# Attention inside an eight-core network: row-leading DRAM scratch, another overlay of buffers, one row copy on VectorE, scores between the turned tiles

## The chip, the cores and the metric

One Trainium2 chip, all 8 cores of it; the same program runs on each, on its own inputs. The time is device microseconds of the slowest core for one execution of the whole program. TensorE's clock has the levels 1.2 and 2.4 GHz; the profile gives it as the granted share, 0.50 or 1.00.

## What is computed

Two layers of a network for an input of 2 x 1,024 x 128. The change is in the first piece alone, a self-attention with 16 heads of 8 channels whose scores are multiplied by a decay over the distance, after a modulated layer norm:

```python
q = (x @ Wq.T + bq).reshape(B, T, H, hd)
k = (x @ Wk.T + bk).reshape(B, T, H, hd)
v = (x @ Wv.T + bv).reshape(B, T, H, hd)
scores = jnp.einsum('bqhd,bkhd->bhqk', q, k) * scale
lag = jnp.abs(idx[:, None] - idx[None, :])
scores = scores * jnp.exp(-alpha * lag * DT)
attn = jax.nn.softmax(scores, axis=-1)
out = jnp.einsum('bhqk,bkhd->bqhd', attn, v).reshape(B, T, D)
```

A gated feed-forward layer with experts, a state-space mixer and a second layer with experts follow. A core has one of the two inputs and hands back 256 of its 1,024 tokens. The attention is done for all 16 heads and 1,024 queries on every core.

## The kernel before

**Data.** `head_projections` makes queries and keys in float32 and splits each into three bfloat16 parts (`NPART = 3`), so that a product of 8 of the 9 pairs of parts has float32's accuracy. The split values lie in `t.plain` with (pair of heads, channel, head) on the partitions. To stack the parts on TensorE's rows they go through DRAM: `store_plain` writes them to `q_parts` and `k_parts`, and `load_queries` and `load_keys` read them back, each part repeated up to three times, onto 24, 24 and 16 neighbouring partitions (one such load for queries of 24 rows, 96 KB). A second set, the folded one, has the decay multiplied into queries and keys (`t.prod`, its parts `t.parts`); it serves the key blocks off the diagonal, where the decay is a product of a factor of the query and one of the key. It goes the same way with `store_folded` and `load_folded`, into `t.qf` and `t.kf`, behind three rows at the head of each half (`LINE = 3`).

**Order of the loads.** Pairs 0 and 1 (group 0) are stored first (`slice(0, 2)`: 32 rows) on SyncE's queue; pairs 2 to 7 (96 rows) later, the plain ones on ScalarE's queue, the folded ones on SyncE's. GpSimd issues the first keys, SyncE the first queries. `load_folded` of group 0 goes out on SyncE (`e = 0`) and ScalarE (`e = 1`), after `folded_stored` says that the small stores have landed. Groups 1 to 3 are loaded by SyncE, group 1 after all stores.

**The pipeline.** There are 128 units: one head, one block of 128 queries, all 1,024 keys. Four heads are a group, and eight units (4 heads x 2 query blocks) a chunk, 16 chunks in all. For unit k:
- TensorE `scores(k)` (L928): the exact scores into one of two banks.
- VectorE (L1051): times decay, into `t.held[c % 2]`, with the row's maximum into `t.rowmax`. Before unit 8, the first that writes `held[1]`, it waits for `folded_stored` in full.
- GpSimd `lower(k)` (L862): subtracts the maximum from the two diagonal key blocks; after eight units `lines(c)` makes three bfloat16 rows of the negated maxima.

Ten units later (`LAG = 10`) come the weights, one key block b of the chunk for each unit. Blocks 0 and 1 are on the diagonal and are turned (`turn`, L941, eight 128x128 transposes each); with block 0 the rows of the maxima are turned too (`turn_lines`, L951). ScalarE takes them out of PSUM into the three head rows of `t.qf` (`put_lines`, L1072, two copies, for partitions 0 to 2 and 64 to 66). Blocks 2 to 7 are computed by `across` (L973) from `t.kf` and `t.qf`, with the maxima as three of the 51 rows of a half. ScalarE takes every block's two tiles through the exponential (`exps`, L1062), and two units later TensorE multiplies by the values (`values`, L998). The tiles between TensorE and ScalarE are a ring of three: a tile is filled again once `emptied` counts it. After the eighth block ScalarE saves the sums (`save`, L1078).

TensorE's program is written out by one loop:

```python
if 0 <= k - LAG < UNITS:
    weights(k - LAG)
if k + AHEAD < UNITS:
    scores(k + AHEAD)
if 0 <= k - LAG - BEHIND:
    values(k - LAG - BEHIND)
```

**Overlay.** All of these tiles are cut from one `attention_arena` by `attention_tiles`. Before, `prod`, `parts` and `plain` lie one behind another over `qf`, `held[1]`, the second plain tile and `probsT`.

## Time and profile before

| | |
|---|---|
| median of 3 runs | 669.05 us (667.39 to 670.76) |
| profiled execution | 669.29 us, the slowest core's span 667.5 us (core 6) |
| cores' spans | 661.3 to 667.5 us, mean granted clock 0.789 to 0.801 |
| busy: TensorE, VectorE, ScalarE, GpSimd | 468.4, 417.2, 371.1, 249.6 us |
| DMA | 29.20 MB, mean 44 GB/s |

The profile is of one execution, core 6 in all rows. PE is TensorE's matmuls, PEld its weight loads, DVE VectorE, ACT ScalarE, POOL GpSimd, SPq and ACTq the queues on which SyncE and ScalarE issue DMAs. A window's DMA share is the mean busy share of 16 DMA engines.

### The profile page before, as it was taken

What the parts mean: (1) busy time and instruction counts of PE and PEld (TensorE: products, weight loads), DVE (VectorE), ACT (ScalarE), POOL (GpSimd) and SP (SyncE); (2) the same over time, 40 slices, a digit from 0 to 9 for tenths busy, and PEclk for the clock granted to TensorE, in tenths of its full rate; (3) what the DMA queues carried; (4) which work ended last, traced back from release to release, by engine and by line L of the source; (5) the groups of instructions that cost most, each with busy time, mean ns of one, the idle gap of its engine ahead of it and who ended that gap; (6) DMA issues with size and microseconds to landing.
All of it is one profiled execution on the core that took longest, in us unless ns stands there. A gap on an engine that the chain in (4) does not pass through costs nothing. (4 is left out here: it accounts for less than half of the span.)

```text
span 667.5 us, 8925 instructions; the slowest of 8 cores (661.3 to 667.5 us)
## 1 busy us (share of the span) xinstructions
PE 468.4 (70%) x2952; PEld 233.0 (35%) x2952; DVE 417.2 (63%) x850; ACT 371.1 (56%) x646; POOL 249.6 (37%) x390
## 2 busy tenths in 40 slices
PE   3603000699999999997549978996986537776698
PEld 2400000344434343434316655633543111111476
DVE  3685000688888888823654658455666989997432
ACT  4560000489989899895532323306736758775542
POOL 3456100366566665664001126000230248886100
PEclk9955555699999999998558996995995855555599
DMA  8122153151332410000000000000007000000000
GB/s 258 64 87 101 46 121 136 58 107 66 86 87 72 102 46 1 2 1 1 0 0 1 0 0 1 1 0 0 1 0 289 1 0 0 1 0 0 1 0 9
DMA packets 7350, 29.20 MB, mean 44 GB/s; under 512 B 1896, under 2 KB 2792, under 8 KB 6536
## 3 DMA queue, kind: packets, MB, share of 16 engines
q1 hardware_dynamic: 5281, 26.04, 12.7%
q10 hardware_dynamic: 1063, 2.06, 1.3%
q0 software_dynamic: 960, 0.53, 0.3%
q8 instruction: 24, 0.39, 0.2%
q14 instruction: 22, 0.18, 0.1%
HBM read 23.38 MB, written 5.24 MB: 43 GB/s over the span
## 5 line engine op out<-in xcount | busy, mean ns | idle before, releaser
L1051 DVE CUSTOM_DVE_ANT_0 attention_arena<-bank,attention_arena 128x1024 f32<-128x1024 f32 x128 | 149.8, 1222 | 87.0 <-DMA k_folded<-attention_arena 53.5
L1062 ACT ACTIVATE attention_arena<-bank 128x512 f32<-128x512 f32 x256 | 139.3, 596 | 89.4 <-PE bank L941 80.5
L862 POOL TENSOR_TENSOR attention_arena<-attention_arena 128x256 f32<-128x256 f32 x128 | 77.1, 613 | 116.1 <-DVE attention_arena L1051 115.4
L928 PE MATMUL bank<-attention_arena 64*128 64x512 bf16 x256 | 51.8, 404 | 90.0 <-DVE attention_arena L1051 58.3
L998 PE MATMUL bank<-attention_arena 128*32 128x256 f32 x1024 | 81.6, 391 | 0.5 <-ACT raw L1078 0.3
L928 PEld LDWEIGHTS bank<-attention_arena 64*128 64x128 bf16 x256 | 12.5, 95 | 101.6 <-DVE attention_arena L1051 65.2
L2266 POOL TENSOR_TENSOR mixer_arena<-mixer_arena 128x1024 f32<-128x1024 f32 x16 | 37.5, 2347 | 21.1 <-ACT mixer_arena L2209 21.1
L973 PE MATMUL bank<-attention_arena 51*128 51x256 bf16 x384 | 37.8, 275 | 4.7 <-POOL attention_arena L894 2.6
L2220 ACT ACTIVATE bank<-mixer_arena 128x1024 f32<-128x1024 f32 x32 | 35.7, 1115 | 8.3 <-DVE mixer_arena L2250 8.3
L2182 PE MATMUL bank<-mixer_arena,ident 128*128 128x512 f32 x32 | 33.2, 1141 | 8.1 <-POOL mixer_arena L2275 8.0
L1800 POOL TENSOR_TENSOR scaled_low<-ffn_tile,scaled_high 128x512 fp32r<-128x512 f32 x8 | 10.3, 1290 | 75.8 <-ACT scaled_high L1861 75.8
L941 PE MATMUL bank<-ident,attention_arena 128*128 128x128 f32 x256 | 36.7, 289 | 0.0
L2173 PE MATMUL bank<-mixer_arena,sel_n 96*128 96x512 bf16 x32 | 16.5, 620 | 24.7 <-DVE mixer_arena L2232 13.6
L941 PEld LDWEIGHTS bank<-ident,attention_arena 128*128 128x128 f32 x256 | 28.8, 146 | 13.2 <-ACT attention_arena L1062 12.8
L998 PEld LDWEIGHTS bank<-attention_arena 128*32 128x32 f32 x1024 | 20.3, 108 | 37.5 <-ACT attention_arena L1062 24.9
L2244 DVE CUSTOM_DVE_ANT_0 mixer_arena<-bank,mixer_arena 128x768 f32<-128x768 f32 x32 | 29.4, 955 | 2.5 <-POOL mixer_arena L2266 0.2
L973 PEld LDWEIGHTS bank<-attention_arena 51*128 51x128 bf16 x384 | 11.2, 94 | 46.3 <-ACT attention_arena L1062 39.3
L1584 ACT ACTIVATE scaled_n_high<-ffn_tile 128x512 fp32r<-128x512 f32 x16 | 10.1, 632 | 28.5 <-DVE ffn_tile L1556 28.5
L1125 POOL TENSOR_TENSOR w_low<-ffn_tile,w_high 128x1024 fp32r<-128x1024 f32 x2 | 4.8, 2400 | 53.0 <-ACT w_high L1118 53.0
L1556 DVE TENSOR_TENSOR ffn_tile<-ffn_n,bank 128x512 f32<-128x512 f32 x16 | 10.9, 688 | 19.7 <-PE bank L1475 19.7
L2443 ACT ACTIVATE ex_tmp<-bank,late 128x256 f32<-128x256 f32 x36 | 15.1, 469 | 14.6 <-PE bank L2399 14.4
L2209 ACT ACTIVATE mixer_arena<-bank 128x1024 f32<-128x1024 f32 x16 | 16.4, 1023 | 10.9 <-PE bank L2173 10.9
(369 smaller groups left out, 1007.3 us busy)
## 6 DMA issues: line engine op xcount, KB each, us to landing
late<-exp_w SPq DMA_DIRECT2D x1, 4694.5 KB, 16.3
ffn_tile<-ffn_w SPq DMA_DIRECT2D x1, 3072.0 KB, 17.7
attention_arena<-q_parts SPq DMA_DIRECT2D x32, 96.0 KB
attention_arena<-k_folded SPq DMA_DIRECT2D x7, 288.0 KB
k_folded<-attention_arena SPq DMA_DIRECT2D x3, 576.0 KB
attention_arena<-k_folded SPq DMA_DIRECT2D x7, 192.0 KB
attention_arena<-k_parts SPq DMA_DIRECT2D x12, 96.0 KB
att_tile<-att_w SPq DMA_DIRECT2D x1, 1037.0 KB, 8.2
```

What stands on the lines that cost most here:

```text
L862: nc.gpsimd.tensor_tensor(own(k), own(k), t.rowmax[:, k % 32:k % 32 + 1].broadcast_to([P, 2 * P]), ALU.subtract).then_inc(z.lowered, 1)
L928: mm = nc.tensor.matmul(score[k % 2][:, h * SUP:(h + 1) * SUP], t.q[g % 2][rows, e, u % 2, i * P:(i + 1) * P], t.k[g % 2][rows, e, u % 2, ...
L941: mm = nc.tensor.transpose(tile[:, (2 * q + i) * P:(2 * q + i + 1) * P], own(k)[:, s * P:(s + 1) * P], m.ident[:, :])
L973: mm = nc.tensor.matmul(tiles[tile_of(b, e) % 3][:, q * 2 * P:(q + 1) * 2 * P], t.kf[rows, g % 2, q, keys:keys + P], t.qf[rows, g % 2, q, ...
L998: mm = nc.tensor.matmul(pv[32 * h:32 * (h + 1), :], t.vstat[:, g % 2, j, h, :], t.probsT[:, b % PROBS, h // 2, h % 2, :], start=(s == 0), ...
L1051: nc.vector.tensor_tensor_reduce(weighted(k), score[k % 2][:, :], t.decay[:, start:start + T], 1.0, NEG, ALU.mult, ALU.max, t.rowmax[:, k ...
L1062: nc.scalar.activation(t.probsT[:, b % PROBS, e].rearrange("p q t -> p (q t)"), tiles[tile_of(b, e) % 3], ACT.Exp).then_inc(z.emptied, 1)
L2173: mm = nc.tensor.matmul(psB[:, a:c], t.sel[:, n, :], t.stack[:, a:c], start=True, stop=True)
L2182: nc.tensor.matmul(y, m.ident[:, :], t.g_read[:, n % 2, :, :].rearrange("p h t -> p (h t)"), start=False, stop=n == DS - 1, skip_group_che ...
L2220: nc.scalar.activation(dA[h][:, :], t.span[:, h, :], ACT.Exp, scale=t.A[:, h * DS + n:h * DS + n + 1]).then_inc(z.decayed, 1)
L2244: nc.vector.tensor_tensor_reduce(g, dA[h][:, 0:LEAD], g, 1.0, 0.0, ALU.mult, ALU.add, t.carry[:, at:at + 1]).then_inc(z.folded, 1)
L2266: nc.gpsimd.tensor_tensor(t.g[:, n % GB, 1, :], t.Bs[:, n % BB, :], t.u[:, 1, :], ALU.mult).then_inc(z.pool_driven, 1)
```

## The change

1. **Layout.** The four DRAM tensors have the channel ahead of the part, so a store's DRAM side begins with (pair, channel) rows and a load's with the 8 channels. `load_keys` now has three loads for each side, like `load_queries`, where it had two. Queries and keys are ordered (channel, part) within a copy on both sides, so products are summed in another order.
2. **Overlay.** `prod` lies over `held[1]`, `plain` over `qf`, `parts` over the second `kf`, the second plain tile and the second `vstat`. So VectorE's wait before unit 8 is for `third3` and no longer for `folded_stored`; `load_folded` of group 0 waits for `rest_stored` as well; GpSimd clears the second `kf` and `vstat` ahead of unit 24 instead of all at the start, and SyncE waits for that (`CLEARED`) before group 1's folded loads.
3. **Row copies.** VectorE makes the copy for partitions 64 to 66, ScalarE the other.
4. **Turn.** In TensorE's loop the scores come between: after block 0's two tiles and before its lines, and between the two tiles of block 1.
5. The semaphore for the turned bias is merged with that of the values.

```diff
-        m.q_parts = nc.dram_tensor("q_parts", [NH // 2, NPART, HD, 2, N], BF16).ap()
-        m.k_parts = nc.dram_tensor("k_parts", [NH // 2, 2, NPART, HD, 2, SUP], BF16).ap()
+        m.q_parts = nc.dram_tensor("q_parts", [NH // 2, HD, NPART, 2, N], BF16).ap()
+        m.k_parts = nc.dram_tensor("k_parts", [2, NH // 2, HD, NPART, 2, SUP], BF16).ap()
...
-        queue.dma_start(m.q_folded[pairs, a].rearrange("x d q t -> x (d q) t"), t.parts[rows, a, 0]).then_inc(m.folded_stored, 16)
+        queue.dma_start(m.q_folded[pairs, :, a].rearrange("x d q t -> (x d) q t"), t.parts[rows, a, 0]).then_inc(m.folded_stored, 16)
...
+def repeated(parts, a, n):
+    return parts[:, a].rearrange("d q t -> d (q t)").unsqueeze(1).broadcast_to([HD, n, parts.shape[2] * parts.shape[3]])
+
+def several(parts, n):
+    return parts[:, 0:n].rearrange("d a q t -> d a (q t)")
...
-        sp.dma_start(t.qf[rows, g % 2].rearrange("p q s t -> p (q s t)"),
-                     q[a].unsqueeze(0).broadcast_to([n, HD, 4 * SIDE])).then_inc(m.folded_loaded[e], 16)
-        sp.dma_start(t.kf[rows, g % 2].rearrange("p q c -> p (q c)"), keys[0:n * HD]).then_inc(m.folded_loaded[e], 16)
+        queue.dma_start(t.qf[rows, g % 2].rearrange("p q s t -> p (q s t)"),
+                        repeated(m.q_folded[2 * g + e], a, n)).then_inc(m.folded_loaded[e], 16)
+        queue.dma_start(t.kf[g % 2][rows].rearrange("p q c -> p (q c)"),
+                        several(m.k_folded[2 * g + e], n)).then_inc(m.folded_loaded[e], 16)
...
             sp.wait_ge(m.folded_stored, FOLDED_STORED)
+            sp.wait_ge(m.rest_stored, NPART * PART_STORED)
             load_folded(m, sp, t, 0, 0)
...
+                else:
+                    sp.wait_ge(z.v_ready, CLEARED)
                 for e in range(2):
                     sp.wait_ge(m.folded_loaded[e], FOLDED_LOADED * g)
                     load_folded(m, sp, t, g, e)
...
+                if k == 24:
+                    pool.wait_ge(m.folded_stored, 2 * FOLDED_STORED)
+                    nc.gpsimd.memset(t.kf1_pairs, TWO_ONES)
+                    nc.gpsimd.memset(t.vstat[1][:, :, :, :], 0.0).then_inc(z.v_ready, 1)
+                    pool.wait_ge(z.v_ready, CLEARED)
...
+            def rest_of_weights(b):
+                c, s = divmod(b, QB)
+                if s == 0:
+                    turn_lines(c)
+                elif s == 1:
+                    turn(b, 1, c, 1)
...
                 if k + AHEAD < UNITS:
                     scores(k + AHEAD)
+                if 0 <= k - LAG < UNITS:
+                    rest_of_weights(k - LAG)
...
                 if k == CHUNK:
-                    dve.wait_ge(m.folded_stored, 2 * FOLDED_STORED)
+                    dve.wait_ge(z.third3, 3)
...
+                if k >= LAG + 1 and (k - LAG - 1) % CHUNK == 0:
+                    put_lines((k - LAG - 1) // CHUNK)
+            put_lines(NCH - 1)
...
-                for e in range(2):
-                    rows = slice(KT * e, KT * e + LINE)
-                    ins = nc.scalar.activation(t.qf[rows, (c // 4) % 2, :, side, at:at + 2 * P],
-                                               tiles[lines_tile(c) % 3][rows, :].rearrange("p (q t) -> p q t", q=2), ACT.Copy)
-                ins.then_inc(z.emptied, 1)
+                nc.scalar.activation(lines_place(c, 0), lines_source(c, 0), ACT.Copy).then_inc(z.emptied, 1)
```

SyncE's queue from the last small stores of the folded parts through group 0's loads to the big stores, before (the sizes are those of the DRAM side of a store, of the tile side of a load):

```order
L705 DMA q_folded<-attention_arena 2x16x1536 [waits att_third3]
L707 DMA k_folded<-attention_arena 2x16x3072 [waits att_third3]
L748 DMA attention_arena<-q_folded 24x1x3072 [waits folded_stored]
L750 DMA attention_arena<-k_folded 24x6144
L748 DMA attention_arena<-q_folded 16x1x3072
L750 DMA attention_arena<-k_folded 16x6144
L748 DMA attention_arena<-q_folded 8x3072
L750 DMA attention_arena<-k_folded 8x6144
L705 DMA q_folded<-attention_arena 6x16x1536
L707 DMA k_folded<-attention_arena 6x16x3072
L705 DMA q_folded<-attention_arena 6x16x1536
L707 DMA k_folded<-attention_arena 6x16x3072
```

and with the change:

```order
L715 DMA q_folded<-attention_arena 16x2x1536 [waits att_third3]
L717 DMA k_folded<-attention_arena 16x2x3072 [waits att_third3]
L767 DMA attention_arena<-q_folded 24x1x3072 [waits rest_stored,folded_stored]
L769 DMA attention_arena<-k_folded 24x6144
L767 DMA attention_arena<-q_folded 16x1x3072
L769 DMA attention_arena<-k_folded 16x1x6144
L767 DMA attention_arena<-q_folded 8x3072
L769 DMA attention_arena<-k_folded 8x6144
L715 DMA q_folded<-attention_arena 48x2x1536
L717 DMA k_folded<-attention_arena 48x2x3072
L715 DMA q_folded<-attention_arena 48x2x1536
L717 DMA k_folded<-attention_arena 48x2x3072
```

The order is the same; the stores begin with 16 and 48 instead of 2 and 6, and the first load has one more wait.

TensorE at a turn, chunk 1, before: scores are L928, values L998, turned tiles L941, lines L951.

```order
L928 MATMUL bank<-attention_arena 128x512 x2
L998 MATMUL bank<-attention_arena 32x256 x4
L941 MATMUL bank<-ident,attention_arena 128x128 x8
L951 MATMUL bank<-ident,attention_arena 128x128 x4
L928 MATMUL bank<-attention_arena 128x512 x2
L998 MATMUL bank<-attention_arena 32x256 x4
L941 MATMUL bank<-ident,attention_arena 128x128 x8
L928 MATMUL bank<-attention_arena 128x512 x2
L998 MATMUL bank<-attention_arena 32x256 x4
```

and with the change, where scores are L965, values L1041, turned tiles L978, lines L988:

```order
L965 MATMUL bank<-attention_arena 128x512 x2
L1041 MATMUL bank<-attention_arena 32x256 x4
L978 MATMUL bank<-ident,attention_arena 128x128 x8
L965 MATMUL bank<-attention_arena 128x512 x2
L988 MATMUL bank<-ident,attention_arena 128x128 x4
L1041 MATMUL bank<-attention_arena 32x256 x4
L978 MATMUL bank<-ident,attention_arena 128x128 x4
L965 MATMUL bank<-attention_arena 128x512 x2
L978 MATMUL bank<-ident,attention_arena 128x128 x4
L1041 MATMUL bank<-attention_arena 32x256 x4
L1011 MATMUL bank<-attention_arena 128x256 x4
```

The scores moved ahead of the lines, and between the two tiles of the second turn; nothing was added.

## Rows read from the trace of the kernel before

**Rows 1.** Window: PE, PEld, DVE, ACT, POOL busy us (instructions); PE clock, DMA share, GB/s.
```profile
60.00:121.00 61.00, 4.10 (x16) 0.63 (x12) 7.34 (x13) 0.00 (x0) 5.28 (x15) 0.50 0.31 93
121.00:301.50 180.50, 174.08 (x1948) 76.06 (x1952) 140.35 (x240) 160.00 (x302) 110.96 (x284) 0.98 0.22 57
```

**Rows 2.** Who waited for whom, 60 to 320 us: total, times, longest.
```profile
PE bank L928 <- DVE attention_arena L1051: 58.3, 8, 54.1
...
DVE attention_arena L1051 <- DMA k_folded<-attention_arena: 53.5, 1, 53.5
```

**Rows 3.** Timeline from 35 to 129 us: start, length, engine, line; in brackets idle before.
```profile
35.22 8.71 SPq L725 DMA_DIRECT2D attention_arena<-q_parts  x12
...
36.60 0.17 DVE L306 TENSOR_SCALAR small<-small 128x16 f32<-128x16 f32 x1
...
46.01 10.23 POOL L858 TENSOR_TENSOR attention_arena<-attention_arena 128x1536 bf16<-128x1536 f32 x3 [1.93 <-ACT attention_arena L1092]
...
47.67 2.89 DVE L1037 TENSOR_SCALAR rowg<-rowg 128x16 f32<-128x16 f32 x1
...
56.27 2.13 SPq L707 DMA_DIRECT2D k_folded<-attention_arena  x1
...
81.39 0.72 SPq L748 DMA_DIRECT2D attention_arena<-q_folded  x1
...
120.62 1.23 DVE L1051 CUSTOM_DVE_ANT_0 attention_arena<-bank,attention_arena 128x1024 f32<-128x1024 f32 x1 [53.48 <-DMA k_folded<-attention_arena]
...
128.76 0.56 PE L973 MATMUL bank<-attention_arena 51*128 51x256 bf16 x4
```

**Rows 4.** Busy time in five windows, columns as in Rows 1.
```profile
8.00:18.00 10.00, 4.55 (x16) 3.29 (x17) 4.30 (x23) 4.99 (x11) 3.10 (x6) 1.00 0.91 316
60.00:80.00 20.00, 4.10 (x16) 0.63 (x12) 6.96 (x12) 0.00 (x0) 5.28 (x15) 0.50 0.15 58
84.00:92.00 8.00, 0.00 (x0) 0.00 (x0) 0.00 (x0) 0.00 (x0) 0.00 (x0) 0.50 0.74 118
104.00:112.00 8.00, 0.00 (x0) 0.00 (x0) 0.00 (x0) 0.00 (x0) 0.00 (x0) 0.50 0.38 154
138.00:148.00 10.00, 9.36 (x111) 3.90 (x108) 8.73 (x15) 8.71 (x17) 6.93 (x18) 1.00 0.69 118
```

**Rows 5.** DMA issues: tiles, queue, count, KB each, median us to landing.
```profile
k_folded<-attention_arena SPq DMA_DIRECT2D x3, 192.0 KB
...
attention_arena<-k_folded SPq DMA_DIRECT2D x7, 288.0 KB
...
attention_arena<-q_folded SPq DMA_DIRECT2D x7, 144.0 KB
...
out_channels<-xC SPq DMA_DIRECT2D x1, 128.0 KB, 1.7
```

**Rows 6.** VectorE groups by form, 20 to 305 us: count | busy, mean ns | idle before.
```profile
L1051 DVE CUSTOM_DVE_ANT_0 attention_arena<-bank,attention_arena 128x1024 f32<-128x1024 f32 x128 | 149.8, 1222 | 87.0 <-DMA k_folded<-attention_arena 53.5 <-PE bank L928 33.5
...
L679 DVE COPY attention_arena<-bank 128x512 f32<-128x512 f32 x2 | 1.3, 681 | 0.0
```

**Rows 7.** Timeline of one chunk of four heads' two query blocks.
```profile
202.91 1.09 PE L941 MATMUL bank<-ident,attention_arena 128*128 128x128 f32 x8
...
204.63 1.17 ACT L1072 ACTIVATE attention_arena<-bank 3x512 bf16<-3x512 f32 x2
...
206.96 0.39 PE L973 MATMUL bank<-attention_arena 51*128 51x256 bf16 x4
...
214.05 1.09 PE L941 MATMUL bank<-ident,attention_arena 128*128 128x128 f32 x8
```

**Rows 8.** Timeline of TensorE at the end of the attention.
```profile
299.74 0.39 PE L973 MATMUL bank<-attention_arena 51*128 51x256 bf16 x4 [0.18 <-ACT attention_arena L1062]
...
300.88 0.39 PE L973 MATMUL bank<-attention_arena 51*128 51x256 bf16 x4 [0.18 <-ACT attention_arena L1062]
```

**Rows 9.** Timeline: GpSimd's clearing of the value tile.
```profile
21.62 2.08 POOL L635 MEMSET attention_arena<- 128x2048 f32 x1
```

More of the change, by code:

```diff
@@ L524, in both_halves, with folded_keys, values @@
             tile[:, 4 * T:6 * T].rearrange("p (e q t) -> p e q t", e=2, q=2)
[L526 to L531 removed]
+    def folded_keys():
+        pairs = take(4 * SIDE)
+        return pairs, pairs.bitcast(BF16).rearrange("p (q c) -> p q c", q=2)
+    def values():
+        return take(QB * HG * 32).rearrange("p (k h c) -> p k h c", k=QB, h=HG)
+    held0 = take(2 * HELD).rearrange("p (i c) -> p i c", i=2)
+    plain0 = take(3 * T).bitcast(BF16)
+    t.kf0_pairs, kf0 = folded_keys()
+    vstat0 = values()
     t.vaug = take(NBLK * NH * (HD + 1)).rearrange("p (k h c) -> p k h c", k=NBLK, h=NH)
@@ L693, in store_plain @@
     rows = slice(2 * HD * pairs.start, 2 * HD * pairs.stop)
-    queue.dma_start(m.q_parts[pairs, a].rearrange("x d q t -> x (d q) t"), t.plain[rows, 0, a, :]).then_inc(stored, 16)
+    queue.dma_start(m.q_parts[pairs, :, a].rearrange("x d q t -> (x d) q t"), t.plain[rows, 0, a, :]).then_inc(stored, 16)
     for s in range(NSUP):
-        queue.dma_start(m.k_parts[pairs, s, a].rearrange("x d q t -> x (d q) t"),
+        queue.dma_start(m.k_parts[s, pairs, :, a].rearrange("x d q t -> (x d) q t"),
                         t.plain[rows, 1, a, s * SUP:(s + 1) * SUP]).then_inc(stored, 16)
@@ L720, in load_queries @@
+def load_queries(m, queue, t, g, e, loaded, parts=range(NPART)):
     for a in parts:
         n = NPART if a < NPART - 1 else NPART - 1
-        src = m.q_parts[2 * g + e, a].rearrange("d q t -> d (q t)").unsqueeze(0).broadcast_to([n, HD, 2 * T])
         for s in range(2):
             at = KT * s + a * NPART * HD
-            sp.dma_start(t.q[g % 2][at:at + n * HD, e, :, :].rearrange("p q t -> p (q t)"), src).then_inc(loaded[e], 16)
-def load_keys(m, sp, t, g, e, loaded):
-    third = (NPART - 1) * NPART * HD
-    for s in range(2):
-        k = m.k_parts[2 * g + e, s].rearrange("a d q t -> (a d) (q t)")
-        at = KT * s
-        out = t.k[g % 2][:, e, :, :].rearrange("p q t -> p (q t)")
-        sp.dma_start(out[at:at + third], k.unsqueeze(0).broadcast_to([NPART - 1, NPART * HD, 2 * SUP])).then_inc(loaded[e], 16)
-        sp.dma_start(out[at + third:at + STACK], k[0:(NPART - 1) * HD]).then_inc(loaded[e], 16)
@@ L739, in load_folded, with load_keys @@
-def load_folded(m, sp, t, g, e):
-    q, k = (parts[2 * g + e].rearrange("a d q t -> a d (q t)") for parts in (m.q_folded, m.k_folded))
-    keys = k.rearrange("a d c -> (a d) c")
+            queue.dma_start(t.q[g % 2][at:at + n * HD, e, :, :].rearrange("p q t -> p (q t)"),
+                            repeated(m.q_parts[2 * g + e], a, n)).then_inc(loaded[e], 16)
+def load_keys(m, queue, t, g, e, loaded):
+    for a in range(NPART):
+        n = NPART if a < NPART - 1 else NPART - 1
+        for s in range(2):
+            at = KT * s + a * NPART * HD
+            queue.dma_start(t.k[g % 2][at:at + n * HD, e, :, :].rearrange("p q t -> p (q t)"),
+                            several(m.k_parts[s, 2 * g + e], n)).then_inc(loaded[e], 16)
@@ L744, in load_folded @@
+def load_folded(m, queue, t, g, e):
     at = KT * e + LINE
@@ L780, in decayed_attention @@
     LAG, AHEAD, BEHIND = 10, 2, 2
-    DECAY, GATES = 1, 2
+    DECAY, GATES, CLEARED = 1, 2, 2
     CHUNK = 2 * HG
@@ L795, in decayed_attention, with lines_place, lines_source @@
         spread_before.append(spread_before[-1] + (2 if c % 4 in (1, 2) else 0))
+    def lines_place(c, e):
+        side = 1 if c % 4 == 0 else 0
+        at = (c % 4 - 1 + side) * 2 * P
+        return t.qf[KT * e:KT * e + LINE, (c // 4) % 2, :, side, at:at + 2 * P]
+    def lines_source(c, e):
+        return tiles[lines_tile(c) % 3][KT * e:KT * e + LINE, :].rearrange("p (q t) -> p q t", q=2)
     def weighted(k):
@@ L972, in across @@
                         rows = slice(KT * e, KT * e + FOLDED)
-                        mm = nc.tensor.matmul(tiles[tile_of(b, e) % 3][:, q * 2 * P:(q + 1) * 2 * P], t.kf[rows, g % 2, q, keys:keys + P],
+                        mm = nc.tensor.matmul(tiles[tile_of(b, e) % 3][:, q * 2 * P:(q + 1) * 2 * P], t.kf[g % 2][rows, q, keys:keys + P],
                                               t.qf[rows, g % 2, q, side, at:at + 2 * P], start=True, stop=True)
```

82 lines of the change are left out of this document (40 added, 42 removed).

## The prediction

> **What bounds the kernel now.** I read the run by stages first. From 60 to 121 us core 6 computes almost nothing: VectorE 7.34 us, ScalarE 0, GpSimd 5.28. From 121 to 301.5 us, the rest of the attention, TensorE is busy 174.08 of 180.5 us and ScalarE 160.00 [rows 1]; the code behind it is left alone by the change. The table of waits names the hole: VectorE stands 53.5 us behind the transfers from the arena into `k_folded`, and TensorE 54.1 us behind VectorE [rows 2]. It is the wait in front of unit 8 (`k == CHUNK`): unit 8 writes `held[1]`, which shares columns with `parts`, and those are still being stored.
>
> The timeline shows who is late [rows 3]. GpSimd makes the third parts from 46.01 to 56.24, SyncE issues the last small store at 56.27, and only at 81.39 do the loads of the folded tiles go out. Behind them go the big stores; the last one lets VectorE go on at 120.62. TensorE's first folded matmul (L973, key block 2 of chunk 0) starts at 128.76.
>
> Why is it slow? I read the windows as engines in use, 16 x the DMA share, and as GB/s for each [rows 4]. From 60 to 80 us: 16 x 0.15 = 2.4 engines, 58 GB/s, 24 each. From 104 to 112: 16 x 0.38 = 6.1 engines, 154 GB/s, 25 each. The stores of the first stretch begin with 2 pairs on their DRAM side, those of the second with 6 (`2x16x...` and `6x16x...` in SyncE's order). So the leading count sets how many engines work, at 25 GB/s each, and 10 to 13 stand idle. The weight load at 8 to 18 us has 128 rows: 14.6 engines, 316 GB/s. From 84 to 92 and from 138 to 148, where folded loads run, something else limits: 11 to 12 engines get 118 GB/s in all, 10 each.
>
> **The change, part by part.** Chunk 0's folded matmuls need both loads of group 0. What has to come before them?
>
> *1. Stores with 16 or 48 leading rows.* I take all 16 engines for them, by the pattern 2 to 2.4 and 6 to 6.1. All small stores but the last are issued before 56.27; that one is 192 KB, 2 us at 100 GB/s, and a 128 KB transfer takes 1.7 us to land [rows 5]. With the issue it is in at 60.5 instead of 81.39. ScalarE's nine big plain stores (1,152 KB: 96 rows of 4 KB and three parts) go out from 48 on, slowed now by the few shared engines; at 150 GB/s they take 8 us and are in by then too. So the new wait for `rest_stored` ahead of the folded loads costs nothing; were they late, each 150 KB left would cost 1 us.
>
> *2. Folded loads of group 0.* The tiles of one half take 288 + 192 + 96 and 144 + 96 + 48 KB (three, two and one copies [rows 5]), both halves 1,728 KB. All twelve loads now lead with 8 rows, so 8 engines. Two bounds from rows 4: at 25 GB/s each it is 200 GB/s and 8.6 us; at the 10 GB/s each of the slow windows 80 GB/s and 21.6 us. I take the total of those windows, 118 GB/s, since it is the same bytes to the same rows: 14.6 us. With 1 us for the start they are in at 76, bounds 70 and 83. The big folded stores stand behind them on SyncE's queue and use what the loads leave.
>
> TensorE is ready sooner. VectorE's preparation ends at 50.6 [rows 3], keys and queries come on 8 engines instead of 2 and 3, and a unit takes 149.8 / 128 = 1.17 us [rows 6]. Unit 8 now waits for `third3` alone, there since 56.24. Unit 11 ends at 65, the turn comes at 63 to 64, and the folded matmul could start at 69. GpSimd issues 12 key loads instead of 8, some 3 us more, before its third parts, where it has 1.9 us idle now and an earlier start. So the transfer sets 76 instead of 128.76: **-52.8 us**, bounds -45.8 and -58.8. The granted clock is 0.50 before today's restart [rows 4] and will be at the new one, so that cost stays.
>
> *3. Loads of group 1.* Today they are issued from 120.66, a few microseconds before the restart. Now `folded_stored` is complete at about 82 (three times the small stores' 864 KB, 162 KB on each engine, 6.5 us behind the loads). Then come 24 issues at 8.71 / 12 = 0.73 us [rows 3]: the last at 100, landed by 102 (1,536 KB; at 118 GB/s 13 us, less than the issues). TensorE needs them for unit 34, 20 units past the restart at 11.14 / 8 = 1.39 us: 104. The folded loads of the group are in 15.6 us after 100, at 116 to 118; needed 32 units past the restart, at 121. Margins of 2 to 5 us on estimates: I put **+1 us**, bounds 0 and +6.
>
> *4. The row copies.* The chunk's period, from the turn at 202.91 to that at 214.05, is 11.14 us [rows 7]; there are sixteen. ScalarE loses one of two copies, 0.585 us a period and 9.4 us in all, if it is the bound. Is it? At the turn TensorE runs without a break from 202.91 to the next folded matmul at 206.96: turn, lines, scores, values, turn, scores, values. Then each key block goes round a ring: folded matmul, ScalarE's first exponential, which empties the tile, next folded matmul. At the end of the stage the ring runs alone, with no scores left, and still takes 300.88 - 299.74 = 1.14 us [rows 8]. Four units' worth of turn and six rings are the period, and the copies stand in neither. I take 0, bounds 0 and -9.4.
>
> *5. The reordered turn.* The same matmuls are issued in those 4.05 us. Scores come before the lines and before half of the second turn, 0.3 to 0.5 us earlier each. VectorE spends that on its new copy, 0.68 us by the 512 columns that L679 takes out of PSUM. It waits 33.5 us for scores in the stage, 2.1 a period [rows 6], so the copy and the wait for the lines fit. I take 0; if the next unit is held up by it, 0.68 x 16 = +10.9.
>
> A rule of the Trainium skill speaks against this copy. The row: a 16-column VectorE instruction, L1037, took 2.89 us at 47.67 while GpSimd's L858 ran; its like at 36.60 took 0.17 [rows 3]. SBUF — State Buffer, "SBUF: two separate sides", has VectorE and GpSimd shut each other out of a shared port pair for a whole instruction. By that rule a copy that meets a subtraction of GpSimd (0.61 us) would make the sum up to 9.8 us larger; the page limits it to VectorE's two-port modes and to two SBUF inputs, and this copy has one input, in PSUM, so by the page too the term stays 0.
>
> *6. GpSimd's clearing before unit 24.* 3,072 and 1,024 columns at 2.08 us for 2,048 [rows 9]: 4.2 us. A subtraction takes 0.6 us in a unit of 1.17, so it catches up within eight units, and the turn that needs it is ten units behind. Hidden; without that cover +4.2 once.
>
> The sum, against the profiled execution's 669.29 us: -52.8 + 1 gives 617.5. The median of the runs, 669.05, is 0.24 lower: **617.3 us**.
>
> A second rule bears on part 2. The rows show 118 GB/s for the folded loads [rows 4]. SBUF — State Buffer, "Door 1: The DMA port swizzle", says that a transfer's rate goes by the ports its partitions reach; partitions 3 to 26 reach 7 of 16, an estimate of 190 GB/s. By that the loads would take 9.1 us and the sum would be 612. The measured rate is lower, and I keep it.
>
> **The rivals.**
> - *The loads get 200 GB/s, or ScalarE's copy was on the path.* For it: 24 to 25 GB/s wherever few engines work; ScalarE is busy 89% of the stage. Against: the slow windows; the ring. One or both give 602 to 611.
> - *The next loads come late.* With an early restart, issues of 0.73 us and eight shared engines set when group 1 can begin, or VectorE's copy holds the scores. For it: part 3's margins. Against: later groups have 44.6 us (four periods) for 3.3 MB, 73 GB/s. It gives 622 to 630.
> - *The layout does nothing to the engines.* Then small stores still end at 81.39 and the folded loads before 104, from where on the window holds 6.1 engines' stores alone [rows 4]; only the overlay's wait goes. Restart at 104: 644.
> - *Slower.* The loads now lead with 8 rows and put the 3 repeats on neighbouring partitions. Should an engine fall under the slow windows' 10 GB/s, a group's 3.3 MB outlast its 44.6 us. With x us a group the loss is 3 (x - 44.6), and the first folded loads take 0.53 x instead of 14.6; together they pass 51.8 at x = 57, 57 GB/s, 7 on each engine. At 50 GB/s: 62 + 20 - 51.8 = +30, 699. Against: no window with loads is below 10 each.
>
> **How the numbers follow.** Forecast (restart 70 to 83, period unchanged): 0.58. Faster still: 0.17. Late loads or held scores: 0.14. No change of engines: 0.08. Slower: 0.03. The range of 606 to 630 holds the forecast's own (611 to 629), the late case and half of the faster one: 0.8. A measurement of this kernel tells about 0.5% (3.3 us) from no change. Faster by over 0.5%: 0.97, within it 0.01, slower 0.02.
>
> **What would show it.** Right: no wait of VectorE for `k_folded`; a DMA share near 1 while stores run and near 0.5 while loads do; the first folded matmul at 70 to 83, after a wait for a folded load; turns 11.1 us apart. Wrong: the small stores still on 2.4 engines; TensorE waiting for `q_parts` or `k_parts` before units 32 to 34; a period of 10.5 (ScalarE was the bound) or 11.8 (VectorE's copy is).

## The result and the profile after

The changed kernel takes 619.66 us (median of 4 runs, 619.42 to 619.71) against 669.39 us before in the same comparison: a ratio of 0.926, with a 95% interval of 0.923 to 0.928. The profiled execution took 619.70 us, with core 7 slowest (span 617.9 us; core 6, whose rows stand ahead of the prediction, 614.4). Single executions of some kernels were slower, with half of the cores at a lower clock; they are left out of the times and ratios here and below.

The restart of the attention on core 6 first, as TensorE's timeline shows it (columns as in [rows 3]); then the same core's SyncE queue:

```profile
65.93 0.66 PE L978 MATMUL bank<-ident,attention_arena 128*128 128x128 f32 x4
73.28 0.61 PE L1011 MATMUL bank<-attention_arena 51*128 51x256 bf16 x4 [6.70 <-DMA attention_arena<-k_folded]
...
75.26 0.61 PE L1011 MATMUL bank<-attention_arena 51*128 51x256 bf16 x4
...
82.61 1.09 PE L978 MATMUL bank<-ident,attention_arena 128*128 128x128 f32 x8
```

```profile
55.21 0.53 SPq L717 DMA_DIRECT2D k_folded<-attention_arena  x1
57.85 0.71 SPq L767 DMA_DIRECT2D attention_arena<-q_folded  x1
...
78.84 4.23 SPq L746 DMA_DIRECT2D attention_arena<-q_parts  x6
```

The folded loads go out at 57.85 instead of 81.39, the first folded matmul (L1011, was L973) starts at 73.28 instead of 128.76, and what it waits for is the load into `kf`, as forecast. Group 1's loads leave from 78.84 instead of 120.66. Over the cores the restart lies at 73.28 to 77.54 (median 74.0), before at 124.46 to 128.76 (126.7).

The table of waits of core 7 has no row of VectorE behind `k_folded`, where [rows 2] had 53.5 us. Three of its rows:

```profile
DVE attention_arena L1063 <- PE bank L988: 18.4, 16, 4.9
...
DVE attention_arena L1102 <- PE bank L965: 13.8, 22, 8.1
...
PE bank L1011 <- DMA attention_arena<-k_folded: 8.1, 1, 8.1
```

Windows of core 7 (columns as in [rows 1]; the last three are granted clock, DMA share and GB/s):

```profile
50.00:56.00 6.00, 1.40 (x6) 0.34 (x6) 5.97 (x9) 0.78 (x1) 6.00 (x3) 0.50 0.80 230
...
64.00:76.00 12.00, 5.47 (x26) 3.34 (x24) 5.13 (x9) 2.98 (x5) 4.04 (x10) 0.64 0.89 262
76.00:82.00 6.00, 4.46 (x34) 1.30 (x34) 2.46 (x4) 2.17 (x4) 0.61 (x1) 0.50 0.48 196
84.00:98.00 14.00, 13.68 (x161) 5.44 (x153) 12.62 (x22) 12.03 (x24) 9.53 (x23) 1.00 0.34 105
```

Where [rows 4] had 2.4 engines at 58 GB/s, stores now use 12.8 at 230 (50 to 56), and big stores and group 0's loads together 14 at 262 (64 to 76). Group 1's loads alone use 5.4 (84 to 98). The clock is 0.50 around the restart (76 to 82; restart at 77.54).

**Where the time went**, by slowest core (before core 6, after core 7; the very last folded matmul, the fourth of its row, starts at 301.0 and 253.5): restart 128.76 to 77.54, -51.2; restart to the next turn 7.12 to 8.92, +1.8; from that turn to the last folded matmul +1.9; from there to the end 366.5 to 364.4, -2.1. The sum is -49.6, the difference of the spans and of the profiled times. The +1.9 is more chunk by chunk (+0.163 us in each of 14, 2.3 in all) less a shorter last chunk, both taken up below.

### The profile page after: what moved, and what is told of

Its sections match the earlier page's. It is cut to its first block and busy times, and to the rows that moved or that the text cites. A ratio compares the mean times of both kernels' runs of the same rounds, so it can differ in the third digit from the quotient of the medians.

```text
span 617.9 us, 8946 instructions; the slowest of 8 cores (614.4 to 617.9 us)
## 1 busy us (share of the span) xinstructions
PE 473.1 (77%) x2952; PEld 232.1 (38%) x2952; DVE 426.2 (69%) x866; ACT 363.7 (59%) x630; POOL 250.8 (41%) x396
## 5 line engine op out<-in xcount | busy, mean ns | idle before, releaser
L1116 ACT ACTIVATE attention_arena<-bank 128x512 f32<-128x512 f32 x256 | 140.9, 596 | 50.0 <-PE bank L978 33.1
L1041 PE MATMUL bank<-attention_arena 128*32 128x256 f32 x1024 | 82.5, 395 | 0.4 <-ACT attention_arena L1116 0.2
L965 PE MATMUL bank<-attention_arena 64*128 64x512 bf16 x256 | 52.7, 409 | 25.6 <-DMA attention_arena<-k_parts 13.5
L1011 PE MATMUL bank<-attention_arena 51*128 51x256 bf16 x384 | 38.3, 278 | 11.3 <-DMA attention_arena<-k_folded 8.1
L978 PE MATMUL bank<-ident,attention_arena 128*128 128x128 f32 x256 | 39.6, 290 | 0.0
L2220 PE MATMUL bank<-mixer_arena,sel_n 96*128 96x512 bf16 x32 | 16.5, 620 | 25.4 <-DVE mixer_arena L2279 14.3
L978 PEld LDWEIGHTS bank<-ident,attention_arena 128*128 128x128 f32 x256 | 28.3, 145 | 16.4 <-ACT attention_arena L1116 11.9
L1041 PEld LDWEIGHTS bank<-attention_arena 128*32 128x32 f32 x1024 | 20.4, 108 | 36.2 <-ACT attention_arena L1116 23.9
L1011 PEld LDWEIGHTS bank<-attention_arena 51*128 51x128 bf16 x384 | 11.2, 94 | 53.6 <-ACT attention_arena L1116 34.1
L965 PEld LDWEIGHTS bank<-attention_arena 64*128 64x128 bf16 x256 | 12.7, 96 | 37.6 <-DMA attention_arena<-q_parts 13.7
L1063 DVE CAST attention_arena<-bank 3x512 bf16<-3x512 f32 x16 | 11.0, 689 | 18.4 <-PE bank L988 18.4
```

Source lines behind the costliest of these rows:

```text
L965: mm = nc.tensor.matmul(score[k % 2][:, h * SUP:(h + 1) * SUP], t.q[g % 2][rows, e, u % 2, i * P:(i + 1) * P], t.k[g % 2][rows, e, u % 2, ...
L978: mm = nc.tensor.transpose(tile[:, (2 * q + i) * P:(2 * q + i + 1) * P], own(k)[:, s * P:(s + 1) * P], m.ident[:, :])
L1011: mm = nc.tensor.matmul(tiles[tile_of(b, e) % 3][:, q * 2 * P:(q + 1) * 2 * P], t.kf[g % 2][rows, q, keys:keys + P], t.qf[rows, g % 2, q, ...
L1041: mm = nc.tensor.matmul(pv[32 * h:32 * (h + 1), :], t.vstat[g % 2][:, j, h, :], t.probsT[:, b % PROBS, h // 2, h % 2, :], start=(s == 0), ...
L1116: nc.scalar.activation(t.probsT[:, b % PROBS, e].rearrange("p q t -> p (q t)"), tiles[tile_of(b, e) % 3], ACT.Exp).then_inc(z.emptied, 1)
```

## The experiments

Twelve kernels ran; the text also calls them by their first letters. All ratios are against the kernel before on the same chip. "Restart" is the start of the first folded matmul; "period" is the mean distance between the turns of chunks 1 and 15 on core 6 (before 11.110 us, after 11.273). Both come from TensorE's timeline.

### The layout alone, and everything but the layout

`a_layout_only` is the kernel before with the new DRAM tensors, stores and loads. `b_old_layout` is the changed kernel with those undone:

```diff
-        m.q_folded = nc.dram_tensor("q_folded", [NH // 2, HD, NPART, 2, 2 * SIDE], BF16).ap()
+        m.q_folded = nc.dram_tensor("q_folded", [NH // 2, NPART, HD, 2, 2 * SIDE], BF16).ap()
```

(and so for the other three, their stores and loads.)

> The kernel before with the new DRAM layout and its stores and loads; old overlay (VectorE still waits for folded_stored before unit 8), both row copies on ScalarE, old turn. Theory (the leading count sets the engines): group 0's loads go out at 60, the big stores are complete at 82 to 84, VectorE goes on there and the first folded matmul starts 8 us later at 91: 669.4 - 38 = 631. If only the overlay mattered and not the engines: VectorE waits until 120 as before, 669. If the overlay adds nothing on top of the layout: 620.

> The changed kernel with the old DRAM layout and loads; new overlay, new copies, new turn. Theory: small stores run again on 2 engines until 81, group 0's folded loads are in at about 104, the first folded matmul at 104. Then group 1 starts late, since its loads still go out at 120.7 and its folded tiles landed at 162: needed at 149, so TensorE waits once more, some 13 us: 656 in all. The simpler rival that only the restart counts gives 644.

Measured: 629.88 us for the layout alone (668.87 before in that comparison; ratio 0.941, 0.939 to 0.943), restart at 87.16 to 89.75, period 11.11; expected were 631 and 91. VectorE still waits before unit 8, on the slowest core (2):

```profile
DVE attention_arena L1061 <- DMA k_folded<-attention_arena: 20.4, 1, 20.4
```

Everything but the layout: 669.11 us, ratio 1.000 (0.999 to 1.0015). I had expected 656, so this missed by 13 us. The restart is 24 us earlier (101.47 to 105.14, for 104 expected), and all of it is lost. SyncE's queue and TensorE's timeline on core 2 (L955 are the scores, L1001 the folded matmuls):

```profile
98.90 0.69 SPq L717 DMA_DIRECT2D k_folded<-attention_arena  x1
120.95 4.27 SPq L735 DMA_DIRECT2D attention_arena<-q_parts  x6
```

```profile
135.72 0.61 PE L955 MATMUL bank<-attention_arena 64*128 64x512 bf16 x2 [3.94 <-DMA attention_arena<-k_parts]
...
153.26 0.61 PE L955 MATMUL bank<-attention_arena 64*128 64x512 bf16 x2 [13.67 <-DMA attention_arena<-k_parts]
```

The big stores on few engines still end at 121, where they ended before. Group 1's loads stand behind them, and TensorE, now early, waits for their keys twice, 3.9 and 13.7 us, where I had put one wait of 13; on this core the clock is low behind each (matmuls of 0.61 us instead of 0.39). From chunk 1 to 15 core 2 takes 12.85 us a chunk, 14 x 1.74 = 24.4 us more than before. Moved ahead by the overlay alone, the start of the attention only meets the next transfer. What part 3 of the prediction guards against, loads of group 1 that come late, is real, and it is the layout that prevents it. So the layout is worth 39.0 us alone, the rest nothing alone and 10.2 us on top of the layout.

### Stores wide, loads narrow

```diff
-        m.q_folded = nc.dram_tensor("q_folded", [NH // 2, HD, NPART, 2, 2 * SIDE], BF16).ap()
+        m.q_folded = nc.dram_tensor("q_folded", [NPART, NH // 2, HD, 2, 2 * SIDE], BF16).ap()
```

(and the other three). Stores still lead with 16 and 48 rows, loads with 3, 2 or 1 copies or parts. These are not the loads of the kernel before: there the loads into `kf` took `keys[0:n * HD]`, so they led with 24, 16 and 8 rows, and only those into `qf` led with 3, 2 and 1. The expectation that follows overlooks this. The copies also lie on other partitions than in the changed kernel.

> The changed kernel, but with the DRAM tensors part-outermost ([NPART, pairs, 64, ...]): the stores still lead with 16 and 48 rows, the loads lead with 3, 2 or 1 copies again, as before the change. If only the stores' leading count carried the gain, the small stores still land near 60 us, the first folded matmul stays within 4 us of the changed kernel's (73 to 78), the period stays 11.28 and the time is 619 to 624. If the loads' eight leading rows matter as well (by the pattern of 25 GB/s for each leading row, 3, 2 and 1 engines give at most 150 GB/s for the six load instructions together, and less as the short ones end), the folded loads of group 0 take 18 to 25 us instead of 15 (restart at 80 to 86) and the loads of group 1 come late for unit 34: 628 to 640.

Measured: 655.06 us, ratio 0.980 (0.978 to 0.981), outside the 628 to 640 expected. The small stores are in as early (folded loads issued at 58.91 on core 6), although the part now leads the tensor: what the stores gain goes with their leading rows. But the restart is at 84.94 to 90.66, on seven cores later than the range given. Two windows of core 6, then two rows of the waits of the same core (20 to 320 us):

```profile
72.00:84.00 12.00, 0.00 (x0) 0.00 (x0) 0.29 (x2) 0.00 (x0) 0.61 (x1) 0.52 0.29 110
92.00:104.00 12.00, 11.68 (x128) 4.73 (x132) 10.20 (x17) 9.51 (x19) 7.20 (x20) 0.96 0.17 58
```

```profile
PE bank L1011 <- DMA attention_arena<-k_folded: 26.7, 4, 16.5
...
PE bank L965 <- DMA attention_arena<-q_parts: 26.6, 2, 18.8
```

4.6 and 2.7 engines, 24 and 21 GB/s each. Of the first row 16.5 us are the wait at the restart and 10.2 three later waits for folded tiles. The second row lies wholly ahead of 60 us: it is the wait for the very first queries. The mean period is 12.81 us.

So the leading count sets the engines of loads too. With everything else in place, loads that lead with 8 rows are worth 35.4 us against loads that lead with 3, 2 and 1. How much they are worth against the loads of the kernel before, no run shows: none has those loads with the wide stores. The nearest thing is `b_old_layout`, which has those loads beside narrow stores. On core 2 of `b`, and on core 6 of this run, issue and restart:

```profile
82.60 0.73 SPq L758 DMA_DIRECT2D attention_arena<-q_folded  x1
...
105.14 0.61 PE L1001 MATMUL bank<-attention_arena 51*128 51x256 bf16 x4 [15.27 <-DMA attention_arena<-k_folded]
```

```profile
58.91 0.71 SPq L767 DMA_DIRECT2D attention_arena<-q_folded  x1
...
86.95 0.61 PE L1011 MATMUL bank<-attention_arena 51*128 51x256 bf16 x4 [16.49 <-DMA attention_arena<-k_folded]
```

From the issue of the folded loads to the restart it is 21.3 us in `b`, 28.7 here and 15.4 in the changed kernel, by the median over the cores.

### The big stores held back

```diff
             load_folded(m, sp, t, 0, 0)
+            for e in range(2):
+                sp.wait_ge(m.folded_loaded[e], FOLDED_LOADED)
             for a in range(NPART):
```

> The changed kernel, but SyncE issues the big folded stores only when the folded loads of group 0 have landed. If the stores take bandwidth from the loads (64 to 76 us: 262 GB/s in all with both), the loads get in 2 to 4 us earlier and the restart is at 70 to 73 on core 6 instead of 73.3. If the loads are bounded by their own destination rows, the restart does not move (within 0.5 us). The big stores end 6 to 10 us later (from 82 to about 88 to 92), and with them the loads of group 1; if these are then late for unit 34 (needed about 28 us behind the restart), a new wait of up to 5 us appears at chunk 3 or 4. Time 614 to 618 if the loads gain and group 1 holds, 619.7 if nothing moves, 620 to 625 if group 1 is late.

Measured: 618.51 us, ratio 0.925 (0.924 to 0.926), the changed kernel within the measurement. The restart's median is 73.3 instead of 74.0. Window 62 to 72 of core 6, held and, below it, as changed:

```profile
62.00:72.00 10.00, 4.03 (x23) 2.60 (x21) 4.10 (x7) 2.98 (x5) 3.12 (x6) 0.67 0.46 114
```

```profile
62.00:72.00 10.00, 4.59 (x24) 3.04 (x23) 4.55 (x9) 2.98 (x5) 3.55 (x7) 0.67 0.93 274
```

Alone, the loads get 114 GB/s on 7.4 engines, 15 each; with the stores beside them (14.9 engines) the total is 274 and they end at nearly the same time. The changed kernel, `c`, `d`, `h`, `i` and `j`, which do not hold the stores, have medians of the restart from 72.6 to 74.0, so the 0.7 us are within what varies from run to run: the stores cost the loads nothing that can be seen. The held stores leave group 1's loads at 83.83 instead of 78.84, and no wait appears (period 11.275), so that margin is at least 5 us.

### TensorE kept busy ahead of the restart

```diff
+                    if c == 0:
+                        for _ in range(80):
+                            nc.tensor.matmul(pv[:, 0:P], m.ident16[:, :], m.ident16[:, :], start=True, stop=True)
                     if c % 4 == 0:
                         for e in range(2):
                             pe.wait_ge(m.folded_loaded[e], FOLDED_LOADED * (g + 1))
```

> The changed kernel with 80 matmuls of 128 columns into the unused part of a PSUM bank ahead of TensorE's wait for the folded tiles of group 0, so that TensorE is not idle in the 8 us before the restart. They change nothing of the result. If the 9.33 us from the restart to the first turn of chunk 1 (7.12 in the kernel before, whose idle stretch was longer yet; 7.1 in the run of the layout alone) are long because of the granted clock of 0.50 behind the idle stretch, they become about 7.1 and the time 617.4. If what fills them is something else (ScalarE's or VectorE's backlog), nothing changes: 619.7 within 0.5.

Measured: 617.38 us, ratio 0.9235 (0.922 to 0.925), whose interval touches that of the changed kernel (0.923 to 0.928); the stretch itself tells them apart. From the restart to the next turn it is 6.79 us on six cores (after: 8.28 to 9.55), on cores 1 and 2 still 8.25. Core 0, where the clock stays at 1.00, and core 1, where it does not (L1014 is the folded matmul):

```profile
73.23 0.40 PE L1014 MATMUL bank<-attention_arena 51*128 51x256 bf16 x4 [1.56 <-issue]
...
74.35 0.39 PE L1014 MATMUL bank<-attention_arena 51*128 51x256 bf16 x4
...
75.49 0.39 PE L1014 MATMUL bank<-attention_arena 51*128 51x256 bf16 x4
```

```profile
74.77 0.40 PE L1014 MATMUL bank<-attention_arena 51*128 51x256 bf16 x4 [3.15 <-DMA attention_arena<-k_folded]
...
77.72 0.61 PE L1014 MATMUL bank<-attention_arena 51*128 51x256 bf16 x4
...
79.63 0.39 PE L1014 MATMUL bank<-attention_arena 51*128 51x256 bf16 x4
```

A ring takes 1.12 to 1.14 us at 1.00 and 1.98 at 0.50 (75.26 - 73.28 in the changed kernel). The stretch from the restart to the next turn on core 6, before and with the change:

```profile
128.76:135.88 7.12, 7.12 (x87) 2.30 (x83) 6.76 (x11) 6.39 (x13) 4.09 (x14) 0.97 0.24 75
```

```profile
73.28:82.61 9.33, 9.33 (x84) 2.59 (x84) 6.32 (x11) 6.05 (x12) 4.17 (x14) 0.68 0.31 118
```

Before the change TensorE had run scores and two turns from 121.91 up to the restart, and the granted clock, 0.50 until there, went to 1.00 right behind it (0.50 from 126 to 128.7, 1.00 from 131 to 136). So the low clock cost only 7.12 - 6.79 = 0.33 us in this stretch. Now that work is done 6.7 us ahead of the restart, TensorE stands idle until the load is in, and three rings run at 0.50. That is the +1.8.

### The turn and the row copy

`c_act_both` puts both row copies on ScalarE and leaves the new order. `d_old_turn` restores the old order and leaves VectorE's copy. `h_both_undone` does both. `i_lines_late` makes the second turn whole again and leaves the lines behind the scores; `j_second_split` is its opposite. The edits of the last two:

```diff
                 elif s == 1:
                     turn(b, 1, c, 0)
+                    turn(b, 1, c, 1)
...
-                elif s == 1:
-                    turn(b, 1, c, 1)
```

```diff
                     turn(b, 0, c, 1)
+                    turn_lines(c)
...
-                if s == 0:
-                    turn_lines(c)
-                elif s == 1:
+                if s == 1:
                     turn(b, 1, c, 1)
```

> The changed kernel with both row copies on ScalarE again. Theory (the copies stand in no ring): the period stays at 11.24 us, 619.7 within 1. If taking a copy from ScalarE had gained: up to 9.4 us slower, 629. If VectorE's copy is what lengthened the period from 11.11 to 11.27: 2.3 us faster, 617.4.

> The changed kernel with the old order of the turn (lines before scores, both tiles of the second turn before scores); VectorE keeps its copy. If the new order lengthened the period (an exponential that starts later because half a turn is issued later): 2.3 us faster, 617.4. If it pays for VectorE's copy: slower, up to 0.5 us a period, 8 us. By the forecast (nothing is added to TensorE's 4.05 us): 619.7 within 1.

> The changed kernel with the old turn and both row copies on ScalarE: of the change only the layout, the overlay and the clearing are left. Undoing the turn alone gave 617.1 (period 11.107), undoing the copy alone 618.2 (period 11.195). If the two add, the period is 11.03 to 11.11 and the time 615.5 to 616.5; if they are one cost (the copy only helps or harms by where the new order puts the lines), the period is 11.11 as in the kernel before and the time 617.1.

> The changed kernel, its order of TensorE undone in one half: the second turn is issued in one piece of eight transposes again, the lines still come behind the scores. From the turn of a chunk to its first folded matmul the new order takes 4.31 us in each of 15 chunks, the old one 4.06. If each change of the kind of matmul costs about 0.085 us (two more of them by the split turn, one more by the lines behind the scores), it takes 4.13 to 4.16 here; if the split costs it all, 4.06. The stretch behind it in chunks 5, 9 and 13 (7.18 us with the new order and VectorE's copy, 7.49 with the old order) stays at 7.18 if it is the earlier scores that bring GpSimd's spreading of the lines forward, and then the mean period is 11.10 to 11.13 and the time 617.3; it goes back to 7.49 if not, with a period of 11.19 and 618.5.

> The changed kernel, the other half undone: the lines come ahead of the scores as before, the second turn stays split around the second scores. By 0.085 us for each change of kind 4.21 to 4.24 us from the turn to the first folded matmul; 4.31 if the split costs it all; 4.06 if the lines' place does. The time 618.5 to 619.7 (mean period 11.20 to 11.27).

Measured, the chunk cut in two (turn to first folded matmul; from there to the next turn in chunks 1, 5, 9 and 13, core 6):

| | order | copy | turn part | rest, chunks 1, 5, 9, 13 | period | ratio |
|---|---|---|---|---|---|---|
| changed | new | VectorE | 4.31 | 7.18 | 11.273 | 0.926 |
| c | new | ScalarE | 4.31 | 6.90 | 11.196 | 0.924 |
| d | old | VectorE | 4.06 | 7.49 | 11.107 | 0.922 |
| h | old | ScalarE | 4.06 | 7.50 | 11.108 | 0.925 |
| i | lines late | VectorE | 4.16 | 7.50 | 11.215 | 0.925 |
| j | second split | VectorE | 4.21 | 6.91 | 11.094 | 0.923 |

The ratios' intervals (0.0015 to 0.004 to either side) overlap; the periods tell the kernels apart, alike on all eight cores to 0.01 us. `d` and `h` have the period of the kernel before: the new order lengthened it, and the copy on VectorE changes it only together with the whole new order (`i` and, below, `l`, with late lines alone, have 11.215 and 11.213). (The times in us resolve less: `h`, with 618.7, lies above the 617.1 expected for its period.) The turn part in the changed kernel, and in `d`:

```profile
206.85 1.09 PE L978 MATMUL bank<-ident,attention_arena 128*128 128x128 f32 x8
207.87 0.39 PE L965 MATMUL bank<-attention_arena 64*128 64x512 bf16 x2
208.19 0.40 PE L988 MATMUL bank<-ident,attention_arena 128*128 128x128 bf16 x4
208.52 0.64 PE L1041 MATMUL bank<-attention_arena 128*32 128x256 f32 x8
209.09 0.66 PE L978 MATMUL bank<-ident,attention_arena 128*128 128x128 f32 x4
209.68 0.39 PE L965 MATMUL bank<-attention_arena 64*128 64x512 bf16 x2
210.00 0.66 PE L978 MATMUL bank<-ident,attention_arena 128*128 128x128 f32 x4
210.59 0.64 PE L1041 MATMUL bank<-attention_arena 128*32 128x256 f32 x8
211.16 0.39 PE L1011 MATMUL bank<-attention_arena 51*128 51x256 bf16 x4
```

```profile
204.32 1.09 PE L978 MATMUL bank<-ident,attention_arena 128*128 128x128 f32 x8
205.25 0.39 PE L988 MATMUL bank<-ident,attention_arena 128*128 128x128 bf16 x4
...
206.46 1.09 PE L978 MATMUL bank<-ident,attention_arena 128*128 128x128 f32 x8
207.48 0.39 PE L965 MATMUL bank<-attention_arena 64*128 64x512 bf16 x2
...
208.37 0.39 PE L1011 MATMUL bank<-attention_arena 51*128 51x256 bf16 x4
```

TensorE runs without a break in both. Eight float32 transposes in one piece take 1.02 us up to the scores; in two pieces of four, 0.59 + 0.59: +0.15. A turn followed by the scores keeps TensorE 1.02 us, by the lines 0.93: +0.09 to +0.10. So 4.06 + 0.15 + 0.10 = 4.31, and `i` and `j` have one of the two each (4.16, 4.21). Both lie in the ranges written down for an equal price of 0.085 us for each change of kind (4.13 to 4.16, 4.21 to 4.24). The finer count is 0.10 for the one change of `i` and 0.075 each for the two of `j`, so equal prices hold to about 0.02 us. The periods missed: `i` was put at 11.10 to 11.13 or 11.19 and `j` at 11.20 to 11.27, since I had given the gain below to the wrong half.

In one chunk of four something is given back. There the fifth key block's folded matmul waits until GpSimd has spread the lines (L926). Two rows of the groups, 80 to 246 us on core 6, of `d` and of `j`:

```profile
L1011 PE MATMUL bank<-attention_arena 51*128 51x256 bf16 x362 | 35.6, 274 | 4.3 <-POOL attention_arena L926 2.6 <-ACT attention_arena L1109 1.6
```

```profile
L1011 PE MATMUL bank<-attention_arena 51*128 51x256 bf16 x364 | 35.7, 274 | 1.8 <-ACT attention_arena L1115 1.5
```

With the second turn split (`j`) the wait is gone (6.91); with it whole (`i`, `d`, `h`) it stays at 7.5, wherever the lines are. The split lets the second scores out 0.5 us earlier, and GpSimd spreads only when it has lowered that unit. Late lines put by VectorE bring 0.28 of it back (7.18 against 6.90). I had put the gain on the earlier first scores; `i` shows that wrong. That the split's gain runs through VectorE and GpSimd is read from the program's waits, not tried by itself.

The last chunk shows what the table leaves out. From its turn to the last folded matmuls it takes 9.11 to 9.12 us in every kernel where VectorE makes its copy (changed, `d`, `i`, `j`), and 9.46 where ScalarE makes both (before, `c`, `h`). There are no more scores to issue there, and ScalarE's second copy costs 0.35 us, once.

### Two versions with the restart kept warm

`k_old_turn_warm` is `d` with 110 idle matmuls, `l_lines_late_act_warm` is `i` with both copies on ScalarE and the same 110.

> The changed kernel with the old order of the turn and 110 idle matmuls of 128 columns ahead of the restart (80 left two cores 3.0 and 3.2 us of idleness, after which their clock fell to half in the first ring; six cores with 1.6 to 2.4 us kept it). If the two effects add: 2.3 us by the period (11.107), 2.3 to 2.9 by the clock (restart to turn 6.8 to 7.1 us on all eight cores): 614.3 to 615.2. If the idle matmuls delay a core whose transfer is in early, 615.5. It should beat the changed kernel by 0.7 to 0.9%.

> Lines behind the scores, second turn whole, both row copies on ScalarE, 110 idle matmuls ahead of the restart. If the prices found so far hold (0.085 us for each change of kind; 6.90 us instead of 7.49 in chunks 1, 5, 9 and 13 by the earlier scores with the lines put by ScalarE alone), the period is 11.02 to 11.04 and the time 613.3 to 614.3, about 1 us below the kernel with the old turn and VectorE's copy. If the earlier scores alone don't bring the spreading forward, the period is 11.19 and the time 616.

Measured: `k` 615.68 us, ratio 0.9206 (0.9185 to 0.9228), `l` 615.13 us, 0.9213 (0.9185 to 0.9241); against 0.926 (0.923 to 0.928) for the changed kernel: `k` is clearly below it, the interval of `l` overlaps. `l` has a period of 11.213 and 7.49 us in chunks 1, 5, 9 and 13, where 11.02 to 11.04 and 6.90 were expected: scores ahead of the lines bring GpSimd's spreading no earlier, also with both copies on ScalarE. Its stretch behind the restart is 6.79 us on all eight cores. In `k` seven cores take 6.79 us to the next turn, core 1 took 8.19:

```profile
66.32 6.31 PE L1002 MATMUL bank<-ident 128*128 128x128 bf16 x110
74.49 0.39 PE L1014 MATMUL bank<-attention_arena 51*128 51x256 bf16 x4 [1.85 <-DMA attention_arena<-k_folded]
...
75.67 0.61 PE L1014 MATMUL bank<-attention_arena 51*128 51x256 bf16 x4
```

By the medians `k` is 4.0 us under the changed kernel where I had expected 4.5 to 5.4. `j` with 110 idle matmuls has the parts of the best period and was not run.

## Why the prediction held, and where it did not

- **Part 1, stores on all engines.** Held: 12.8 engines and 230 GB/s with stores alone, 14 to 15 and 262 to 274 with loads beside them. The small stores were in at 57.85 to 60.44 for 60.5.
- **Part 2, folded loads of group 0: -52.8.** Held in total: the cores' medians of the restart differ by 52.7, the slowest cores by 51.2. The rate was right (118 taken, 114 measured alone). What the rate rested on was weaker than it looked, and here there was luck. The 118 GB/s came from windows with 11 to 12 engines at 10 GB/s; the same total came from 7.4 engines at 15. The reason given, the same bytes to the same rows, leaves two things out: half of the old loads, those into `kf`, led with 24, 16 and 8 rows (`keys[0:n * HD]`), and in the window of 84 to 92 SyncE had issued big stores behind the loads, so that its 118 GB/s need not be loads alone. That 8 leading rows make 8 engines was right; the rival with 25 GB/s for each did not come. Why each engine gives 15 in these loads and 21 to 24 in `e` is open. The second rule quoted, from the Trainium skill (SBUF — State Buffer, "Door 1: The DMA port swizzle"), gave 612 by an estimate of 190 GB/s; the run with the stores held has 114, so the measurement stays.
- **Part 2, the clock: a step that failed.** "The granted clock is 0.50 before today's restart and will be at the new one, so that cost stays." The clock is 0.50 at both restarts, but the cost does not stay: it was 0.33 us on core 6 and became 2.5. The stretch grew by 1.8 us by the slowest cores, 2.2 on core 6, since TensorE is now idle ahead of the restart where it had been running. Run `g` shows it: with TensorE busy the stretch takes 6.79.
- **Part 3, group 1's loads: +1, measured 0.** No wait in the changed kernel, nor with the stores held 5 us longer. Run `b` shows what the estimate guarded against, with the narrow stores.
- **Part 4, row copies: 0.** Held but for the last chunk: 11.107 and 11.108 with the old order, so in the other chunks ScalarE's lost copy is worth nothing, and VectorE's costs nothing. (In the argument on the ring, "four units' worth of turn" should be two, for key blocks 0 and 1.) In the last chunk "the copies stand in neither" fails, by 0.35 us. The rule of the Trainium skill on the shared port pair (SBUF — State Buffer, "SBUF: two separate sides") would by its limits leave the copy alone, and the traces agree: in `d` nearly every copy of cores 2 and 6 runs beside an instruction of GpSimd, in the changed kernel two of sixteen do, and a copy takes 689 ns in both. With the new order the copy costs 0.28 us in one chunk of four, as a wait of GpSimd for late lines.
- **Part 5, the turn: a step that failed, 0 against +0.25 a chunk.** "The same matmuls are issued in those 4.05 us" was the error: the same matmuls in another order take 4.31. With 0.3 to 0.6 us given back in chunks 1, 5, 9 and 13, the period grew by 0.163 us, 2.3 us over 14 chunks; the last chunk gives 0.35 of it back.
- **Part 6, clearing: hidden**, no wait behind it.

Against these +3.7 us stands a shorter piece behind the attention, -2.1 on the slowest cores and -1.4 by the medians over the cores, which the prediction did not have. The first 43 us of it (before, then after, core 6):

```profile
301.00:344.00 43.00, 22.69 (x116) 13.02 (x112) 22.49 (x101) 20.70 (x40) 7.00 (x3) 0.64 0.00 1
```

```profile
249.70:292.70 43.00, 21.30 (x124) 12.61 (x120) 22.50 (x101) 20.89 (x41) 6.99 (x3) 0.78 0.00 1
```

Nearly the same work has a higher granted clock (TensorE got 124 instructions done instead of 116). With the old order of the turn this piece has medians of 365.7 to 366.2 (before, `a`, `d`, `h`, `k`), with the new order or half of it 364.1 to 365.4 (changed, `b`, `c`, `f`, `g`, `i`, `j`, `l`). But `e` has the new order and 365.9, and the cores of one kernel differ by up to 3 us (`j`: 363.7 to 366.6). So it tends to go with the order of the turn, it is not shown to come from it, and why is open.

By the slowest cores, the forecast of 617.5 for the profiled execution becomes the measured 619.7 so: restart +1.6, group 1 -1, clock +1.8, turn and last chunk +1.9, the piece behind the attention -2.1. The cause of the gain is the one forecast; that the time came within 2.2 us is in part luck, since an unforeseen gain took away half of two misses.

## What to carry over

Before moving a computation ahead of a transfer, look at the next transfer in the queue: the overlay gained 24 us at the first wait and lost them at the second, until the layout had made both short. Choose the dimension that leads on the DRAM side so that it is at least as large as the number of engines, and ask it of loads as well as of stores. And in a stretch where TensorE never stands still, the order of its matmuls has a price of its own.

## What the runs showed of the hardware

- Eight float32 transposes of 128x128 took 1.02 us in one piece and twice 0.59 in two pieces; in front of bfloat16 scores they took 0.09 to 0.10 longer than in front of bfloat16 transposes.
- Loads of 24 neighbouring partitions with 8 leading rows ran on 7.4 engines at 15 GB/s each, and stores beside them raised the total from 114 to 274 GB/s while the restart moved by no more than it does between runs (0.7 us by its median).
- After 1.85 us of idleness on one core (`k`), and 3.0 to 3.2 on two (`g`), the granted clock fell to 0.50 within two rings; after 1.6 and 2.4 us on two others (`g`) it did not. What decides it is open.
